# A block kernel's output product: one float32 product against three products of rounded parts

### What is the reference?

```python
h = _layernorm(x) * (1 + ca) + sa
# linear attention: q, k = elu(..) + 1, causal prefix sums of k v^T and of k, 16 heads of 16
merged = (numer / (denom + 1e-6)).transpose(0, 2, 1, 3).reshape(b, n, 256)
x = x + ga * (merged @ Wo.T + bo)              # ga: a row of 256 gains
h = _layernorm(x) * (1 + cb) + sb
# feed-forward of width 704, inputs and weights quantised to FP4 in blocks of 16
x = x + gb * fp4_linear(silu(fp4_linear(h, w_gate)) * fp4_linear(h, w_up), w_down)
```

### What was edited?

The output product is now three products of rounded parts. The gains' product goes back into `wo_raw`; ACT rounds it to `woH`, POOL makes the rest `woL`. ACT's copy of the transposed `merged` is now rounded (`mergedTH`), and DVE makes the rest, `mergedTL`. PE does high by high and high by low where the product stood, and low by high behind the numerators' transposes and their product with the state. DVE's sum with `X` moves from ahead of `merged` of tile `s - 1` to behind it. `hqTH` and `hqTL` are the same tiles as before at another place in memory.

```diff
-        woT = sb("woT", [P, DC, D])
+        woH, woL = (sb(n, [P, DC, D], F32R) for n in ("woH", "woL"))
...
-        mergedT = sb("mergedT", [P, 2, DC, P])
+        mergedTH, mergedTL = (sb(n, [P, 2, DC, P], F32R) for n in ("mergedTH", "mergedTL"))
...
 (POOL)
-                nc.gpsimd.tensor_tensor(woT[:], wo_raw[:], ga_row[:].unsqueeze(1).broadcast_to([P, DC, D]),
-                                        ALU.mult).then_inc(W["wo_ready"], 1)
+                nc.gpsimd.tensor_tensor(wo_raw[:], wo_raw[:], ga_row[:].unsqueeze(1).broadcast_to([P, DC, D]),
+                                        ALU.mult).then_inc(W["wo_full"], 1)
...
+            def output_weights_low():
+                pool.wait_ge(W["woH_ready"], 1)
+                nc.gpsimd.tensor_tensor(woL[:], wo_raw[:], woH[:], ALU.subtract).then_inc(W["wo_ready"], 1)
...
                 if s == GAIN_SLOT + 1:
                     output_weights()
+                if s == GAIN_SLOT + 3:
+                    output_weights_low()
...
 (ACT)
+            def output_weights_high():
+                act.wait_ge(W["wo_full"], 1)
+                nc.scalar.activation(woH[:], wo_raw[:], ACT.Copy).then_inc(W["woH_ready"], 1)
...
-                    nc.scalar.activation(mergedT[:, u % 2].rearrange("p c n -> p (c n)"), work("mT", s - 2)[:, 0:D],
-                                         ACT.Copy).then_inc(S["mergedT_ready"], 1)
+                    nc.scalar.activation(mergedTH[:, u % 2].rearrange("p c n -> p (c n)"), work("mT", s - 2)[:, 0:D],
+                                         ACT.Copy).then_inc(S["mergedTH_ready"], 1)
...
+                if s == GAIN_SLOT + 2:
+                    output_weights_high()
...
 (PE)
-                pe.wait_ge(S["mergedT_ready"], u + 1)
+                pe.wait_ge(S["mergedTH_ready"], u + 1)
                 if u == 0:
                     pe.wait_ge(W["wo_ready"], 1)
+                for w in (woH, woL):
+                    for ch in range(DC):
+                        nc.tensor.matmul(b[:, 0:D], mergedTH[:, u % 2, ch, :], w[:, ch, :], start=(w is woH and ch == 0),
+                                         stop=False, skip_group_check=True)
+
+            def output_low(t):
+                u = t - PAST
+                b = banks[:, BANK[("y", t)], :]
+                pe.wait_ge(S["mergedTL_ready"], u + 1)
                 for ch in range(DC):
-                    last = nc.tensor.matmul(b[:, 0:D], mergedT[:, u % 2, ch, :], woT[:, ch, :],
-                                            start=(ch == 0), stop=(ch == DC - 1))
+                    last = nc.tensor.matmul(b[:, 0:D], mergedTL[:, u % 2, ch, :], woH[:, ch, :], start=False,
+                                            stop=(ch == DC - 1), skip_group_check=True)
                 last.then_inc(S["y_ready"], 1)
...
                     u2 = s - 2 - PAST
-                    b = take(BANK[("mT", s - 2)], (S["mergedT_ready"], u2 + 1))
+                    b = take(BANK[("mT", s - 2)], (S["mergedTL_ready"], u2 + 1))
...
                     output_product(s - 2)
                 if is_own(s - 1):
                     numerators_by_token(s - 1)
+                if is_own(s - 2) and s <= FFN_SLOT:
+                    output_low(s - 2)
...
                 if T == 1:
                     output_product(TILES - 1)
+                    output_low(TILES - 1)
...
 (DVE)
+            def merged_low(t):
+                u = t - PAST
+                b = work("mT", t)[:, 0:D]
+                dve.wait_ge(S["mergedTH_ready"], u + 1)
+                nc.vector.tensor_tensor(mergedTL[:, u % 2].rearrange("p c n -> p (c n)"), b,
+                                        mergedTH[:, u % 2].rearrange("p c n -> p (c n)"), ALU.subtract).then_inc(S["mergedTL_ready"], 1)
+
             def attention(s):
...
                 if "v0" in jobs:
                     values(g, 0)
+                if is_own(s - 2) and s <= FFN_SLOT:
+                    merged_low(s - 2)
                 if "q1" in jobs:
...
                     last.then_inc(S["state_ready"], 1)
-                if is_own(s - 2):
-                    u, t = s - 2 - PAST, s - 2
-                    dve.wait_ge(S["y_ready"], u + 1)
-                    dve.wait_ge(S["xg_ready"], u + 1)
-                    nc.vector.tensor_tensor(x_of(t), work("y", t)[:, 0:D], x_of(t), ALU.add).then_inc(S["x1_ready"], 1)
                 if is_own(s - 1):
...
                     nc.vector.tensor_tensor(merged[:, o % 2, :].rearrange("p (h e) -> p h e", e=DH), numer[:, :, 0:DH],
                                             rden[:].unsqueeze(2).broadcast_to([P, HEADS, DH]), ALU.mult).then_inc(S["merged_ready"], 1)
+                if is_own(s - 2):
+                    u, t = s - 2 - PAST, s - 2
+                    dve.wait_ge(S["y_ready"], u + 1)
+                    dve.wait_ge(S["xg_ready"], u + 1)
+                    nc.vector.tensor_tensor(x_of(t), work("y", t)[:, 0:D], x_of(t), ALU.add).then_inc(S["x1_ready"], 1)
...
                         dve.wait_ge(W["wdL_ready"], WD_JOBS)
+                    if s == FFN_SLOT + 1:
+                        merged_low(TILES - 1)
                     feed_forward(s - FFN_SLOT)
```

More of the change, by code:

```diff
@@ L176, in adaln_block @@
         hT = sb("hT", [P, 2, DC, GW])
-        hqTH, hqTL = (sb(n, [P, 2, FC, P], F32R) for n in ("hqTH", "hqTL"))
         ex = sb("ex", [P, 2, GW])
@@ L223, in adaln_block @@
         hs = sb("f_hs", [P, FF])
+        hqTH, hqTL = (sb(n, [P, 2, FC, P], F32R) for n in ("hqTH", "hqTL"))
         f_xn, xc, h2 = sb("f_xn", [P, 2, D]), sb("f_xc", [P, 2, D]), sb("f_h2", [P, 4, D])
@@ L250, in adaln_block @@
             kvbH_ready kvb_step kvb_parts_ready kvb_full kvb_rows_ready bias_in gain_full gain_copied gain_step gain_ready rows_full rows_ready gabo_step gabo_ready
-            wo_ready absmax_ready scale_ready nsc_ready rcp_ready v_ready a_ready s_ready q_ready wq_ready
+            wo_full woH_ready wo_ready absmax_ready scale_ready nsc_ready rcp_ready v_ready a_ready s_ready q_ready wq_ready
             weights_full weightsH_ready guL_ready wdL_ready""".split()
@@ L258, in adaln_block @@
             v_full vext_ready kt_ready ktok_ready score_ready maskA_ready copyB_ready maskB_ready
-            numT_ready numTsb_ready numer_ready den_ready rden_ready merged_ready kv_ready state_ready mT_ready mergedT_ready y_ready xg_ready
+            numT_ready numTsb_ready numer_ready den_ready rden_ready merged_ready kv_ready state_ready mT_ready mergedTH_ready mergedTL_ready y_ready xg_ready
             x1_ready bn1_ready mv1_ready var1_ready rstd1_ready nmr1_ready""".split()
```

### What does the profiler show before the change?

The page is one execution under the profiler, slowest core; times in us unless marked ns, Lnnn a source line. Parts: engine busy times, 40 slices in busy tenths (PEclk is TensorE's granted clock), DMA queues, the critical chain, the costliest instruction groups (busy, mean ns, idle before and its releaser), DMA issues.

```text
span 184.5 us, 3428 instructions; the slowest of 8 cores (182.1 to 184.5 us)
## 1 busy us (share of the span) xinstructions
PE 166.5 (90%) x1173; PEld 127.5 (69%) x1173; DVE 139.2 (75%) x351; ACT 101.2 (55%) x208; POOL 110.3 (60%) x161
## 2 busy tenths in 40 slices
PE   7889979579999999999999979957999999999684
PEld 7783635334677854678777768845988888889563
DVE  1917899793496892585968998599999998786940
ACT  3225979969748967482957545352443533343310
POOL 5502466399048998024592998789788775344430
PEclk9999999999999999999999999996999999999889
DMA  5899991000000000000000000000000000100000
GB/s 130 202 293 264 326 298 44 2 0 0 0 2 4 0 4 0 0 4 2 0 5 0 4 0 0 0 4 0 2 28 5 28 28 0 32 0 28 28 28 28
DMA packets 6692, 8.41 MB, mean 46 GB/s; under 512 B 530, under 2 KB 5522, under 8 KB 6676
## 3 DMA queue, kind: packets, MB, share of 16 engines
q1 hardware_dynamic: 6528, 8.19, 14.8%
q10 hardware_dynamic: 148, 0.01, 0.1%
HBM read 7.16 MB, written 1.05 MB: 44 GB/s over the span
## 4 chain that ended last, share of the span: by engine, by line
PE 55%; DVE 25%; issue 6%; DMA 4%; POOL 4%; ACT 3%; SPq 0%; POOLq 0%; DVEq 0%
PE banks L1054 8%; PE banks L888 8%; PE banks L1072 6%; DMA wmod_sb<-wmod 4%; PE banks L915 4%; PE banks L897 4%; PE banks L979 4%; PE banks L935 3%; PE banks L967 3%; DVE f_hmax L1376 2%; DVE f_h L1369 2%; PE banks L850 2%; PE banks L948 2%; PE banks L944 2%; DVE f_hs L1352 2%
## 5 line engine op out<-in xcount | busy, mean ns | idle before, releaser
L1054 PE MATMUL banks<-guH,f_xqTH 128*128 128x512 f32 (+1 forms) x48 | 19.3, 402 | 0.0
L1054 PE MATMUL banks<-guL,f_xqTH 128*128 128x512 f32 (+1 forms) x48 | 18.5, 386 | 0.0
L1054 PE MATMUL banks<-guH,f_xqTL 128*128 128x512 f32 (+1 forms) x48 | 18.4, 382 | 0.0
L1072 PE MATMUL banks<-wdH,hqTH 128*128 128x256 f32 (+1 forms) x48 | 15.7, 326 | 2.4 <-DVE hqTL L1322 2.4
L850 PE MATMUL banks<-wqkv,hT 128*128 128x512 f32 x32 | 15.6, 609 | 0.8 <-ACT hT L613 0.7
L888 PE MATMUL banks<-hT,wqkv 128*128 128x512 f32 x32 | 14.9, 602 | 1.3 <-ACT cb_row L566 0.9
L474 POOL TENSOR_TENSOR f_ha<-f_ha,f_hnsc 128x704 f32<-128x704 f32 (+2 forms) x10 | 11.4, 1148 | 7.3 <-DVE f_ha L1359 7.0
L487 POOL TENSOR_TENSOR f_hv<-f_h,f_hr 128x704 f32<-128x704 f32 (+2 forms) x10 | 11.5, 1153 | 6.1 <-DVE f_hr L1382 6.1
L1239 DVE SCALAR_TENSOR_TENSOR phiT<-banks,bqk,ex 128x512 f32<-128x512 f32 x8 | 6.0, 751 | 11.8 <-ACT ex L648 11.8
L445 POOL TENSOR_SCALAR_AFFINE_SELECT sT<-sT 128x1024 f32<-128x1024 f32 x8 | 8.7, 1092 | 9.2 <-ACT sT L685 9.2
L1072 PE MATMUL banks<-wdL,hqTH 128*128 128x256 f32 (+1 forms) x48 | 14.2, 295 | 0.0
(11 more groups left out here) (180 smaller groups left out, 508.2 us busy)
## 6 DMA issues: line engine op xcount, KB each, us to landing
X<-x_own SPq DMA_DIRECT2D x2, 512.0 KB, 13.1
wmod_sb<-wmod SPq DMA_DIRECT2D x1, 1024.0 KB, 12.8
out<-X SPq DMA_DIRECT2D x8, 128.0 KB, 1.8
raw_d<-w_down SPq DMA_DIRECT2D x1, 704.0 KB, 10.3
raw_gu<-w_gate SPq DMA_DIRECT2D x1, 640.0 KB, 10.7
raw_gu<-w_up SPq DMA_DIRECT2D x1, 640.0 KB, 10.8
phiT<-x_first SPq DMA_DIRECT2D x2, 256.0 KB, 3.1
wmod_sb<-wmod SPq DMA_DIRECT2D x1, 512.0 KB, 8.0
```

Of the source, the lines that this page charges most:

```text
L1054: last = nc.tensor.matmul(banks[:, 3 * p + piece, 0:w], x[:, p, kc, :], g[:, kc, lo:lo + w], start=(n == 0), stop=(n == len(products) - 1))
L1072: last = nc.tensor.matmul(y_ps, a[0:rows, p, f, :], w[0:rows, f, :], start=(n == 0), stop=(n == len(products) - 1))
```

### How long did it take before?

| | us |
|---|---|
| median of 3 runs (range) | 187.32 (187.03 to 187.59) |
| the profiled execution, its own time | 186.21 |
| its span on the slowest core (all cores) | 184.5 (182.1 to 184.5) |
| busy: PE | 166.5 (90%) |
| busy: PE's weight loads | 127.5 (69%) |
| busy: DVE | 139.2 (75%) |
| busy: ACT | 101.2 (55%) |
| busy: POOL | 110.3 (60%) |
| chain that ended last: PE / DVE / issue | 55% / 25% / 6% |

### Did it help?

The edit cost 0.86% of the run time.

The changed kernel takes 188.29 us in the median against 186.78 us for the kernel before, timed beside it (17 runs each). Over the undisturbed runs, those in which no die ran at a lower clock than the other, the ratio is 1.0086 (95% interval 1.0059 to 1.0113): the change makes the kernel slower, by about 1.6 us. Timed a second time, in the same way, it came to 1.0096 (1.0058 to 1.0133).

A forecast was written before the change was run, and what follows sets the result against it. PE bounds slots 12 to 14, then DVE sets the time (about 103 to 107 and 121 to 147 us). PE's saving and three costs, -0.4 + 0.2 + 0.4 + 0.25 = +0.45 us, gave 187.6 us, range 186.7 to 188.4.

The forecast's parts named there:

- the likeliest case, no change: Whole kernel: 187.6 us, no measurable change; chance 0.46 for the same, 0.22 for faster, 0.32 for slower.
- The new product is cheaper on PE: PE, slots 10 to 16: six products take 0.78 us instead of 0.86; at most 0.6 us saved, 0.4 us counted.
- the new subtraction costs 0.2 us in the slots: DVE, slot 14: a 0.36 us low part meets 0.25 us of idle time before the denominators; 0.2 us counted.
- The last tile's subtraction costs 0.4 us: DVE, straight ahead of `f_xs` at 121.26 us: the last low part lies on the chain and adds 0.4 us.
- ACT's rounding of the weights costs 0.25 us: ACT, ahead of slot 9: one more 128x512 copy takes 0.6 us, of which 0.25 us reaches PE.
- The later sum with X costs nothing by itself: DVE: the moved sum stands behind `merged`, which starts no later than before, so it adds nothing by itself.
- Part of the cost may be taken up by waits further on: After the changed slots: later waits may absorb part of the summed +0.45 us; no size given.

### Why was the prediction right in part?

The forecast was 187.6 us, no measurable change, from the sum -0.4 + 0.2 + 0.4 + 0.25 = +0.45 us. The measured ratio is 1.0086 (1.0059 to 1.0113), a kernel that is about 1.6 us slower. The range of 186.7 to 188.4 us held the median of 188.29 us, but the likeliest case, no change, did not come true, and the range held in part by luck. It was laid around 187.32 us, the median of three runs; over the 17 runs the kernel before took 186.78 us. The measured 1.6 us on top of 187.32 would have been 188.9 us, above the range.

**The main cause** of the measured outcome is that the change brought a delay at three places where PE or DVE had little time to spare, and each delay reached the end: ACT's rounding of the weights ahead of its copy of the numerators (0.42 us), the later sum with X, which holds a PSUM bank that PE wants (0.50 us), and DVE's subtraction for the last tile (0.48 us). Together they are 1.4 us, of which the cheaper product paid back about 0.4. Counted from a core's first scores to the first of its last tile's down products (the stretch below), the kernel before needs 120.57 us, the change 121.62 us, and the change with the three places undone, without the low part of the last tile, 120.16 us (ratio to the kernel before 0.9987, interval 0.9950 to 1.0024).

Point by point:

- *The new product is cheaper on PE, by 0.08 us in each slot, 0.4 us in all.* The direction was right, the term too small. Four high products take 0.47 us and the two low ones 0.23 us of PE's time (what lies between their neighbours on the chain), together 0.70 us against 0.86 us. In slot 12 it was more: the float32 product there had stood 1.10 us on the chain, and slot 12 shrank by 0.53 us. With the three costly places undone the kernel was 0.41 us ahead of the one before; with DVE's 0.24 us of the next point added, the new product is worth some 0.65 us.
- *DVE has only 0.25 us of idle time in slot 14, so the new subtraction costs 0.2 us in the slots.* This held: slot 14 grew by 0.15 us and the time from slot 15 to the first gate and up product by 0.09.
- *The last tile's subtraction costs 0.4 us, straight on the chain.* Right in mechanism, small in size: without it the stretch was 0.48 us shorter. It lasts 0.36 us, and by its delay `f_xs` fell behind the start of a POOL operation and took 0.90 us instead of 0.36; before, the same POOL operation had stretched the later `f_xa` (0.62 us against 0.41), so 0.33 us of that are new. Of the two together 0.48 us reached the end; where the rest went was not followed.
- *ACT's rounding of the weights costs 0.25 us.* The mechanism held (it delays the copy of the numerators, for which PE waited 0.22 us), the size was 0.42 us: with the rounding moved to slot 10, where ACT waits for PE anyway, the stretch was 0.42 us shorter. The prediction took the time to spare as 0.35 us, from a row of the chain that starts at 63.74. PE's transposes in fact started at 63.58, 0.19 us behind the copy's end, and 0.6 us less 0.19 is 0.41 us.
- *The later sum with X costs nothing by itself, since it stands behind `merged`, which starts no later.* **This is the step that failed.** The forecast counted nothing for it; it looked at DVE's order and not at who waits for the sum with X, which frees the PSUM bank of the output product. In slot 11 the weight transposes behind use that very bank, and PE waited 0.67 us for it. With the sum put ahead of `merged` in that one slot, slot 12 began 0.60 us sooner and the stretch was 0.50 us shorter.
- *Part of the cost may be taken up by waits further on.* Hardly: of the 0.45 us at slot 10, 0.42 were left at the end, of the 0.60 us at slot 12, 0.50, and the three gains added up, 1.40 us singly and 1.46 us together.

Beyond these 1.05 us the measured time holds some 0.5 us more, within an interval of 1.1 to 2.1 us for the whole. On one chip 15 of 56 cores of the change had a mean clock of 0.97, and 4 of 80 of the kernel before; the time of a kernel is that of its slowest core, and that core was 1.58 us later. Such a core of the change has PE at 1.2 GHz near 11 us, near 125 us and near 173 us. Ahead of the second PE stands idle for 3.7 us; with this gap filled by products that nobody reads, the second was gone on every core and the time was no shorter (1.0101 of the kernel before, 1.0056 to 1.0145), since DVE sets the pace there. In that kernel 13 of 40 cores had a mean clock of 0.98 and took 185.78 us, as long as the cores with 0.97 before the gap was filled (185.76). What remains is that the first and the third, which do cost, met on one core more often in the change (in the profiles on 5 of the 8 cores with the first, against 0 of 3 before). That a schedule 1 us later causes this was only argued from these counts; it stays open, and no run isolates it.

### What carries over to other kernels?

When an operation is moved back in a queue, ask who waits for what it releases, a buffer above all, and not only whether its result is needed later; a table of which job takes which bank next would have shown that wait, 0.67 us here. When the slowest of several cores is compared, first subtract the core's start and sort the cores by granted clock: from a common mark the schedule here repeated within some 0.05 us, and differences of 0.4 us could be told apart in one profile, where five rounds of timing give an interval of over 1 us. A setup operation of 0.65 us in a stage where an engine's queue is full costs most of its length; two slots later, where that engine waited for another, it was free.

### What did the runs show of the hardware?

A stretch at 1.2 GHz is not a cost by itself: near 125 us, with DVE busy for 4.8 of 5 us, removing it from all eight cores changed the 121.6 us by nothing, while the one near 173 us costs about 1.5 us on each core that has it. Some cores ran at 1.2 GHz about twice as long near 125 us, and on most of them that did cost: 124.91 us from the first scores to the end of the last down product on core 0 of the change against 124.22 on core 1, and some 0.6 us on four cores of the kernel with the three places undone, but only 0.07 us on one core of the kernel with the sum put back in slot 11. And a DVE operation of 0.36 us took 0.90 us when it began 0.12 us after a POOL operation instead of 0.16 us before one.
